# A decoder layer on one core: the gate's softmax and mix inside its first loop, and a triangular solve held in PSUM

## The diff under test

Solve: VectorE's three columns are held in PSUM (`t_ps`), and every four rows that are done are copied to SBUF, transposed by a matmul and split at once. The low half is now made by subtracting the high half through a matmul with a negative identity, and a second copy of ScalarE. GpSimd keeps its column in SBUF.

Gate: the loops of the first part are unrolled, 16 units. ScalarE takes over the high halves and the copies of the statistics. VectorE does softmax and mix of a quarter (four units) while the loop works on the next quarter, all of the mix; GpSimd has the low halves only. The floor of the probabilities is 0.02 times the sum, so that one normalisation is left, and the temperature goes into the exponential's scale. The small functions of temperature and residual move to the head of the stage. `quarter`, `logits_of` and `four` are views of a quarter.

```diff
+        minus_ident = sb("minus_ident16", [P, P], F16)
+        whole = ctx.enter_context(nc.psum_tensor("dl", [P, 8 * 512], F32))
+        bank = [whole[:, n * 512:n * 512 + 512] for n in range(8)]
+        t_ps = whole[:, 2 * 512:].rearrange("p (t c j) -> p t c j", c=CT - 1, j=C)
...
-            nc.vector.memset(t_u[:], 0.0).then_inc(t_clear, 1)
-            dve.wait_ge(t_clear, 1)
-            for c in range(CT):
-                ones = flat[:, c * C:c * C + (C - 1) * (CT * C + 1) + 1:CT * C + 1]
-                nc.vector.memset(ones, 1.0).then_inc(t_one, 1)
             dve.wait_ge(nu_dve, C // 8)
             dve.wait_ge(nu_act, C // 8)
-            dve.wait_ge(t_one, CT)
+            nc.vector.memset(whole[:, 2 * 512:], 0.0).then_inc(t_clear, 1)
+            dve.wait_ge(t_clear, 1)
+            for c in range(CT - 1):
+                first = 2 * 512 + c * C
+                ones = whole[:, first:first + (C - 1) * ((CT - 1) * C + 1) + 1:(CT - 1) * C + 1]
+                nc.vector.memset(ones, 1.0).then_inc(t_one, 1)
+            dve.wait_ge(t_one, CT - 1)
             for s in range(C - 1):
-                substitute(nc.vector, step, nu, t_u, tmp, s, 0, 3)
-            for m in range(C // 4):
-                dve.wait_ge(tt_hi, m + 1)
-                nc.vector.tensor_tensor(
-                    tt[:, :, 1, :].rearrange("p t (h n) -> p t h n", h=H)[:, :, :, 4 * m:4 * m + 4],
-                    bank[m % 8][:].rearrange("p (n t h) -> p t h n", n=4, h=H),
-                    tt[:, :, 0, :].rearrange("p t (h n) -> p t h n", h=H)[:, :, :, 4 * m:4 * m + 4],
-                    ALU.subtract).then_inc(tt_lo, 1)
+                substitute(nc.vector, step, nu, t_ps, tmp[:, 0:768], s, 0)
+                if s % 4 == 2:
+                    step.settle()
+                    nc.vector.tensor_copy(t_u[:, s - 2:s + 2, 0:CT - 1, :], t_ps[:, s - 2:s + 2]).then_inc(t_stored, 1)
...
+            nc.gpsimd.memset(t_u[:, :, CT - 1, :], 0.0).then_inc(t_pool, 1)
+            pool.wait_ge(t_pool, 2)
+            first = (CT - 1) * C
+            nc.gpsimd.memset(flat[:, first:first + (C - 1) * (CT * C + 1) + 1:CT * C + 1], 1.0).then_inc(t_pool, 1)
...
-                substitute(nc.gpsimd, step, nu, t_u, tmp, s, 3, 4)
+                substitute(nc.gpsimd, step, nu, t_u[:, :, CT - 1:, :], tmp[:, 768:], s, CT - 1)
...
-                act.wait_ge(tt_turned, m + 1)
-                nc.scalar.activation(tt[:, :, 0, :].rearrange("p t (h n) -> p t h n", h=H)[:, :, :, 4 * m:4 * m + 4],
-                                     bank[m % 8][:].rearrange("p (n t h) -> p t h n", n=4, h=H),
-                                     ACT.Copy).then_inc(tt_hi, 1)
+                for a, ready, stored in ((0, tt_turned, tt_hi), (1, tt_rest, tt_lo)):
+                    act.wait_ge(ready, m + 1)
+                    nc.scalar.activation(
+                        tt[:, :, a, :].rearrange("p t (h n) -> p t h n", h=H)[:, :, :, 4 * m:4 * m + 4],
+                        bank[m % 2].rearrange("p (n t h) -> p t h n", n=4, h=H), ACT.Copy).then_inc(stored, 1)
...
+                pe.wait_ge(t_stored, m + 1)
+                pe.wait_ge(sub_pool, 2 * (4 * m + 3))
+                if m >= 2:
+                    pe.wait_ge(tt_lo, m - 1)
                 for s in range(4):
-                    last = nc.tensor.transpose(bank[m % 8][:, s * P:s * P + P], t_u[:, 4 * m + s].rearrange("p c j -> p (c j)"), g.ident[:])
+                    last = nc.tensor.matmul(bank[m % 2][:, s * P:s * P + P],
+                                            t_u[:, 4 * m + s].rearrange("p c j -> p (c j)"), g.ident[:],
+                                            start=s == 0, stop=False, skip_group_check=True)
                 last.then_inc(tt_turned, 1)
-def substitute(engine, step, nu, t_u, tmp, s, c0, c1):
-    n, rows, cols = c1 - c0, C - 1 - s, s + 1
-    part = tmp[:, c0 * 256:c0 * 256 + n * rows * cols].rearrange("p (t c j) -> p t c j", c=n, t=rows)
-    factor = nu[:, s, :].rearrange("p (c t) -> p t c", c=CT)[:, s + 1:C, c0:c1]
+                pe.wait_ge(tt_hi, m + 1)
+                pe.wait_ge(t_pool, 1)
+                nc.tensor.matmul(
+                    bank[m % 2], minus_ident[:],
+                    tt[:, :, 0, :].rearrange("p t (h n) -> p n t h", h=H)[:, 4 * m:4 * m + 4],
+                    start=False, stop=True, skip_group_check=True).then_inc(tt_rest, 1)
...
+def substitute(engine, step, nu, t_rows, tmp, s, c0):
+    n, rows, cols = t_rows.shape[2], C - 1 - s, s + 1
+    part = tmp[:, 0:n * rows * cols].rearrange("p (t c j) -> p t c j", c=n, t=rows)
+    factor = nu[:, s, :].rearrange("p (c t) -> p t c", c=CT)[:, s + 1:C, c0:c0 + n]
     if s:
         step.settle()
     step(engine.tensor_tensor(part, factor.unsqueeze(3).to_broadcast([P, rows, n, cols]),
-                              t_u[:, s:s + 1, c0:c1, 0:cols].to_broadcast([P, rows, n, cols]), ALU.mult))
+                              t_rows[:, s:s + 1, :, 0:cols].to_broadcast([P, rows, n, cols]), ALU.mult))
     step.settle()
-    below = t_u[:, s + 1:C, c0:c1, 0:cols]
+    below = t_rows[:, s + 1:C, :, 0:cols]
...
-            with pool.Fori(0, B // 2) as t:
-                for k in range(2):
-                    pool.wait_ge(h_hi, t * 2 + k + 1)
-                    nc.gpsimd.tensor_tensor(h16[:, k, 1].rearrange("p h n -> p (h n)"),
-                                            h1[:, k].rearrange("p h n -> p (h n)"),
-                                            h16[:, k, 0].rearrange("p h n -> p (h n)"), ALU.subtract).then_inc(h_lo, 1)
-            pool.wait_ge(p_ready, 1)
-            mix(nc.gpsimd, step, [units(x)[:, CUT:] for x in paths], pr[:, CUT:], U - CUT)
-            step.settle()
-            nc.gpsimd.memset(h1[:, 0, 0, 0:1], 0.0).then_inc(mixed_pool, 1)
+            for i in range(UNITS):
+                k = i % 2
+                pool.wait_ge(h_hi, i + 1)
+                nc.gpsimd.tensor_tensor(h16[:, k, 1].rearrange("p h n -> p (h n)"),
+                                        h1[:, k].rearrange("p h n -> p (h n)"),
+                                        h16[:, k, 0].rearrange("p h n -> p (h n)"), ALU.subtract).then_inc(h_lo, 1)
...
+            act.wait_ge(g.gate_fetched, 16 * 11)
+            nc.scalar.activation(keep[:], keep[:], ACT.Sigmoid).then_inc(keep_ready, 1)
+            step(nc.scalar.activation(temp[:, 1:2], temp[:, 0:1], ACT.Abs))
+            step.settle()
+            step(nc.scalar.activation(temp[:, 1:2], temp[:, 1:2], ACT.Exp, scale=-1.0))
+            step.settle()
+            nc.scalar.activation(temp[:, 1:2], temp[:, 1:2], ACT.Ln, bias=1.0).then_inc(misc_ready, 1)
...
+            def keep_stats(i):
+                act.wait_ge(st_turned, i + 1)
+                nc.scalar.activation(stt[:, i % 2], bank[i % 2][:, 0:2 * P], ACT.Copy).then_inc(stt_ready, 1)
+            def exponent(q):
+                act.wait_ge(e_in, q + 1)
+                act.wait_ge(temp_ready, 1)
+                nc.scalar.activation(logits_of(q), logits_of(q), ACT.Exp, scale=temp[:, 3:4]).then_inc(e_out, 1)
+            def square(q):
+                act.wait_ge(mixed, q + 1)
+                if q >= 2:
+                    act.wait_ge(sq2_read, q - 1)
+                nc.scalar.activation(sq[:, q % 2], quarter(g.short, q), ACT.Square).then_inc(sq2_ready, 1)
+            keep_stats(0)
+            keep_stats(1)
+            for i in range(UNITS):
+                k = i % 2
+                act.wait_ge(h_ready, i + 1)
+                if i >= 2:
+                    act.wait_ge(h_lo, i - 1)
+                for n in range(2):
+                    last = nc.scalar.activation(h1[:, k, 2 * n:2 * n + 2, :].rearrange("p h n -> p (h n)"),
+                                                bank[2 + 2 * k + n][:], ACT.Gelu_apprx_tanh, bias=b1[:],
+                                                scale=1 / W_SCALE)
+                last.then_inc(gelu_done, 1)
+                act.wait_ge(gelu_done, i + 1)
+                if i >= 2:
+                    act.wait_ge(logits_ready, i - 1)
+                nc.scalar.activation(h16[:, k, 0].rearrange("p h n -> p (h n)"),
+                                     h1[:, k].rearrange("p h n -> p (h n)"), ACT.Copy).then_inc(h_hi, 1)
+                if i + 2 < UNITS:
+                    keep_stats(i + 2)
+                if i % PER == 0 and i:
+                    exponent(i // PER - 1)
+                if i % PER == 0 and i >= 2 * PER:
+                    square(i // PER - 2)
+            square(QUARTERS - 2)
+            exponent(QUARTERS - 1)
+            square(QUARTERS - 1)
...
+            def below_maximum(q):
+                e = logits_of(q)
+                dve.wait_ge(logits_stored, PER * (q + 1))
+                step(nc.vector.tensor_tensor(e, e, b2[:].unsqueeze(1).to_broadcast([P, Q, 4]), ALU.add))
                 step.settle()
-                step(nc.vector.reciprocal(one[:, n], one[:, n]))
```

(206 more changed lines are left out.)

3 lines of the change are left out of this document (removed).

## What the kernel has to compute

```python
# delta rule, chunks of 32 tokens, 4 heads of 32
M = where(strict_lower, einsum('bhncd,bhnmd->bhncm', kb, k), 0)
T = solve_triangular(eye + M, eye, lower=True, unit_diagonal=True)
u, w = T @ v, T @ kb
...
# gate: per token and head, 4 paths (short FIR, long FIR, delta, v)
h1 = gelu(concat([hidden, stats], -1) @ mlp1_w.T + mlp1_b)     # 144 -> 128
logits = h1 @ mlp2_w.T + mlp2_b                                # 128 -> 4
p = softmax(logits / softplus(logit_temp), -1)
p = maximum(p, 0.02); p = p / sum(p, -1)
o = p[0]*local_short + p[1]*local_long + p[2]*delta_out + p[3]*v_direct
o = o + sigmoid(conv_res_logit) * local_short
o = rmsnorm(o) * norm_w;  x = x + o.reshape(b, l, 128) @ o_w.T
```

## Where the time went without the edit

| what | value |
|---|---|
| time, median of 3 runs | 1292.57 us (1288.66 to 1293.27) |
| the profiled execution | 1288.27 us, its span 1286.5 us |
| busy over the span | PE 835.6, DVE 847.5, ACT 588.7, POOL 484.5 us |
| granted TensorE clock, mean | 0.804 of full speed |
| solve, VectorE's first to last substitution step | 197.38 to 255.76 us |
| solve, 188 to 256 us | DVE busy 62.2, POOL 53.8, PE 4.3, ACT 2.4 of 68 |
| gate's first loop, 577 to 647 us | PE busy 57.8, DVE 19.6, ACT 33.0, POOL 36.7 of 70 |
| softmax, mix, 647 to 680 us | DVE busy 31.8, POOL 23.5, ACT 2.1, PE 0.0 of 33 |
| mix, squares, root, 680 to 702 us | DVE busy 17.4, POOL 14.4, ACT 5.8, PE 0.0 of 22 |
| a table load of ScalarE | 1.28 us, at the head of 7 of the loop's 8 turns |

### Its profile

The page is one execution under the profiler, slowest core; times in us unless marked ns, Lnnn a source line. Parts: engine busy times, 40 slices in busy tenths (PEclk is TensorE's granted clock), DMA queues, the critical chain, the costliest instruction groups (busy, mean ns, idle before and its releaser), DMA issues. The chain is left out here.

```text
span 1286.5 us, 29364 instructions
## 1 busy us (share of the span) xinstructions
PE 835.6 (65%) x10578; PEld 608.0 (47%) x10578; DVE 847.5 (66%) x1857; ACT 588.7 (46%) x1098; POOL 484.5 (38%) x450
## 2 busy tenths in 40 slices
PE   3895660055663599949701468999986626988981
PEld 2554450044552256627601355665655625666660
DVE  6346769969987635652288846878785585555555
ACT  4565340066667733334512345565653613444443
POOL 0223537812000012424665032323231446777771
PEclk9996555579995589978955668999998557999996
DMA  7110000022210366620000030000000201111117
GB/s 207 56 65 17 0 1 0 0 95 82 91 60 2 130 215 225 226 72 1 0 1 0 0 131 1 2 1 1 2 1 1 59 8 32 53 51 53 51 51 206
DMA packets 63663, 72.40 MB, mean 56 GB/s; under 512 B 7192, under 2 KB 52272, under 8 KB 63072
## 3 DMA queue, kind: packets, MB, share of 16 engines
q1 hardware_dynamic: 59040, 61.98, 14.6%
q0 software_dynamic: 4544, 9.32, 2.6%
HBM read 43.36 MB, written 13.24 MB: 44 GB/s over the span
## 5 line engine op out<-in xcount | busy, mean ns | idle before, releaser
L1870 POOL TENSOR_TENSOR xes<-xes,xrs 128x1024 f32<-128x1024 f32 x32 | 60.9, 1902 | 168.4 <-DVE xrs L1941 168.4
L2278 ACT ACTIVATE fh<-ff 128x512 f32<-128x512 f32 x71 | 42.4, 597 | 105.0 <-PE ff L80 105.0
L2239 POOL DMA_INDIRECT ff_y<-fys,fto_row x71 | 75.5, 1063 | 26.5 <-issue 18.9
L2226 POOL DMA_INDIRECT fxg<-ff_rows,ffrom_row x71 | 69.3, 976 | 25.7 <-issue 20.4
L2437 DVE COPY fys<-ff 128x128 f32<-128x128 f32 x71 | 20.7, 291 | 72.7 <-PE ff L2528 72.7
L78 PE MATMUL ff<-fxb,expert_w 128*128 128x128 f16 x284 | 65.5, 231 | 0.0
L80 PE MATMUL ff<-fxb,expert_w 128*128 128x128 f16 x284 | 65.3, 230 | 0.0
L2512 PE MATMUL ff<-fone_hot,fb1h 128*128 x284 | 63.8, 225 | 0.7
L79 PE MATMUL ff<-fxb,expert_w 128*128 128x128 f16 x284 | 63.2, 223 | 0.0
L1077 ACT ACTIVATE wide_tt<-s_tt 32x256 f16<-32x256 f16 x128 | 53.0, 414 | 8.7 <-POOL wide_ak L983 6.8
L1413 PE MATMUL fir<-fir_pick,fir_rows_out 128*128 128x64 f32 x256 | 55.7, 299 | 0.0
(11 more groups left out here) (494 smaller groups left out, 3621.9 us busy)
## 6 DMA issues: line engine op xcount, KB each, us to landing
toep<-fir_rows SPq DMA_DIRECT2D x32, 646.0 KB, 3.9
expert_halves<-expert_half SPq DMA_DIRECT2D x8, 512.0 KB, 2.6
s_vb<-vb SPq DMA_DIRECT2D x16, 256.0 KB, 2.3
s_ak<-ak SPq DMA_DIRECT2D x16, 256.0 KB, 2.3
wide_ak<-arena SPq DMA_DIRECT2D x16, 256.0 KB, 2.3
expert_w<-expert_halves SPq DMA_DIRECT2D x4, 1024.0 KB, 9.4
arena<-ff_y SPq DMA_DIRECT2D x8, 512.0 KB, 7.3
x_tok<-in_x SPq DMA_DIRECT2D x4, 512.0 KB, 5.1
```

The costliest lines, as they stand in the source:

```text
L1870: nc.gpsimd.tensor_tensor(heads(es, i), heads(es, i), rs[:, i % DEEP].unsqueeze(2).to_broadcast([P, XH, SKV]), ALU.mult).then_inc(p_ready, 1)
L2226: nc.gpsimd.indirect_dma_start(xg[:, b % XBUF], None, rows_store.ap(), bass.IndirectOffsetOnAxis(from_row[:, b:b + 1], axis=0)).then_inc(g ...
L2239: nc.gpsimd.indirect_dma_start(y_store.ap(), bass.IndirectOffsetOnAxis(to_row[:, b:b + 1], axis=0), ys[:, b % YBUF], None).then_inc(scatte ...
```

## Measured

Run time went down by 2.3%.

The changed kernel takes 1262.22 us (median of 4 runs, 1260.57 to 1262.47), the kernel before beside it 1291.94 us: a ratio of 0.9771, with a 95% interval from 0.975 to 0.9792, or 29.7 us less. The forecast was 1256 us, from 1234 to 1277. The profiled execution took 1261.98 us, its span 1260.1 us.

A forecast was written before the change was run, and what follows sets the result against it. Both stages were taken as serial stretches, the gate's loop bound by a round trip, not VectorE. Gate 7 + 2 - 35, about 26 us less, and solve about 11, together 37, gave 1256 us, from 1234 to 1277.

The forecast's parts named there:

- The solve: PSUM operands cut VectorE's 62 solve operations from 58 to about 46 us; copies give back 4.5; net about 11 us.
- The end of the gate: Behind the gate's loop, the last quarter's softmax, squares, sums and root take about 20 us in place of 55.
- The stage's head: At the gate's start, table loads added ahead of the stage cost 2 us.
- The loop: Gate loop: about 4.5 us a unit, 4 in the first quarter, some 6 for switches and exponentials; 76 against 69.
- The strongest way to a slower kernel: GpSimd stays at 4.1 ns an element in the gate, PSUM gains nothing, unrolled code adds waits: about 1300 us; slower 0.04.

## Looking back

### Why the prediction came out as it did

The time, 1262.2 us against a forecast of 1256, lies in the range, and the direction is right. The gain was 29.7 us instead of 37: the solve came out close to its figure, the gate's loop was under-priced by 13 us, and what lies behind the loop gave 4 us more than forecast.

The main cause of the outcome: the solve gives about 12 us and the gate about 16. With the new solve alone the kernel took 1277.4 us and with the new gate alone 1273.6, beside 1289.9 for the kernel before, 12.5 and 16.3 us less. The gate could have given far more, as its stretch behind the loop fell from 54.6 to 15.8 us, but the loop itself grew by 20, since ScalarE's GELUs had to wait for table switches and for VectorE's mix.

- **The solve: right in mechanism, and in size with some luck.** Forecast: VectorE's 62 operations fall from 58 to 46 us once its operands in PSUM keep it apart from GpSimd, copies give back 4.5, and of the 8 us behind them 3 are left, about 11 in all. These terms add up to 12.5 and not to 11; that slip and a tail that was put 1.5 us too short cancel. In the trace a 768-element addition fell from 1.26 to 0.96 us and GpSimd's 256-element one from 1.31 to 0.72; steps and copies took 50.0 us, and 4.5 were left behind them, 11.7 us in all at the next stage's memset (12.1 when the 0.4 us that this profile was already late ahead of the solve are allowed for). The old solve with GpSimd's steps left out and VectorE still in SBUF needed 46.2 us for the same operations, and that kernel took 1275.1 us beside 1291.3. That shows the disturbance between the two engines as the cause, and not a quicker PSUM. On the page "SBUF — State Buffer", section "SBUF: two separate sides", the Trainium skill says that a VectorE operation with two SBUF inputs and a GpSimd operation that reads SBUF exclude each other for a whole instruction. By that, one input in PSUM is enough to escape, and this trace agrees (0.96 us beside a busy GpSimd). How far the exclusion went in the old solve is another matter: by it a step of both engines would take the sum of what their operations take undisturbed, 3.26 us, and it took 2.64.

- **The end of the gate: right, a little better.** Forecast 20 us from the last logits to the norm in place of 55, measured 15.8 in place of 54.6. All seven operations of the last quarter's mix ran at 1.22 us, since GpSimd is idle by then. The stage's head, with the four small functions moved into it, is 1.3 us longer (13.4 in place of 12.1), forecast 2.

- **The loop: the step that failed.** Forecast: 7 us longer, 76 in place of 69: four units of 4 us, twelve of 4.5 since a low half was put at 3.2 us, and 6 us for switches and exponentials. Measured from the first transposition of the statistics to the last logits: 88.9 us in place of 69.0, so 20 longer. The starts of the GELUs show where the 13 us between 76 and 88.9 lie. The three units in which ScalarE also computes a quarter's exponential take 5.7, 8.5 and 9.9 us, 24.1 in all, where the forecast has 19.5 for them. Another 4.9 us pass from the first transposition to the first GELU, and the last unit takes 7.5 us until its logits are stored instead of 4.5; the old loop had both as well, and the forecast's sum of units left them out. The first four units take 16.4 us, as put.

  The eight units that are left take 36.0 us, exactly the forecast's 4.5 each, but not for its reason, and that is luck. The low halves took 2.3 us each on the average (36.97 us for 16), not 3.2. The forecast priced VectorE and GpSimd disturbing each other as a slower low half; VectorE lost most, with single operations of its mix stretched from 1.2 to 3.0 us by a low half, and ScalarE and TensorE waited. In these units ScalarE waits up to 5.0 us for the next hidden layer: TensorE, idle meanwhile, does it at the lower clock, 0.21 instead of 0.11 us from matmul to matmul, 2 us for its 20.

  Beside the old loop, where a unit took 3.7 us, 13 of the 20 us lie in the three units with an exponential and 7 in the others. In those three the exponential stands in ScalarE's queue ahead of the next GELU, with a switch of 1.28 us on either side, and waits there for VectorE's maximum, ahead of which VectorE has the mix of the quarter before. Runs show that the switches and the mix are nearly the whole of the growth. With the three exponentials in the loop made squares (no switch) the kernel took 1258.8 us, 3.4 less; with the mix of those three quarters left out 1254.7, 7.5 less; with both 1241.3, 20.9 less. Each alone leaves the other to fill the halt: at the second quarter's exponential it is 8.5 us from GELU to GELU in the changed kernel, 8.6 without the switches, 8.0 without the mix and 3.8 without either. Together they bring the loop from first GELU to last logits from 83.9 to 65.5 us, next to the 63.6 of the old loop; 13.2 of these 18.4 us come from the three units with an exponential. On "ScalarE: Activation LUTs", section "What ACT_TABLE_LOAD costs", the Trainium skill gives a switch 1.28 us for the load and 1.38 more for a drain; here the load began 0.02 us after the instruction before it ended, and GELU began 1.30 us after the load began, so the measured 1.28 stands and the drain isn't seen.

- **The strongest way to a slower kernel** was GpSimd at 4.1 ns an element, no gain from PSUM and waits of unrolled code. None of the three appeared: low halves were at 2.1 to 2.8 us for 1024 elements, and the unrolled loop with neither mix nor switches ran nearly at the old loop's pace (65.5 beside 63.6 us).

How the 20 us of the loop divide among waits for VectorE, switches and lower clock was not taken apart further: they overlap, as the runs show, and have no separate prices. Two more things changed with the loop and were not run apart. Seven table loads of 1.28 us that the rolled loop had ahead of its GELUs are gone, and ScalarE has 1.4 us of new work in each unit, the high half (1.06) and the copy of the statistics (0.37). Nor was it tried to put the exponential later in ScalarE's queue, which the account above suggests.

### What to carry to other kernels

Work that is hidden behind a loop should be priced at the points where an in-order engine of the loop's round trip has to wait for it: here 0.4 us of exponentials kept ScalarE from its next GELU for up to 7.3 us (630.76 to 638.04, third quarter: two table loads, 3.3 us of waiting, the exponentials and the squares), as their input was last in another engine's queue. A sum of units is not a loop: the lead-in ahead of the first unit and the way out of the last one, 12 us here, belong to a time that is counted from the loop's first instruction to its last. When VectorE and GpSimd both work from SBUF, put one operand of VectorE in PSUM if there is room; here VectorE's largest addition then took 0.96 us, as without GpSimd, and GpSimd's fell from 1.31 to 0.72. When two suspects sit at the same wait, remove them together as well as singly: gains of 3.4 and 7.5 us were 20.9 in common.

### What was not expected of the hardware

A VectorE operation of 128 elements a partition that takes 0.29 us took 2.00 when it fell in with a running GpSimd subtraction of 1024 elements (610.01 to 612.01, GpSimd's from 609.33 to 611.87); one of 1024 took 3.03 in place of 1.22. GpSimd's was stretched only from 2.12 to between 2.5 and 2.8. By these rows whichever comes second waits, and it is the short operation that pays. In the alternating steps of the old solve the loss was milder: 1.26 instead of 0.96 us for VectorE and 1.31 instead of 0.72 for GpSimd. There the two did not simply take turns: a step of 768 elements on VectorE and 256 on GpSimd took 2.64 us (224.98 to 227.62), while VectorE's two operations take 1.92 us without GpSimd and GpSimd's two 1.34 in the new solve, 3.26 together.
